# Score matmuls of two neighbouring heads alternate between row groups and PSUM banks

## The edit

The function that issued one head's scores now issues those of two neighbouring heads: for each tile and part, first the matmul of the even head, then that of the odd one, which lies in the next row group and goes to the other bank. One semaphore increment by 2 follows the last matmul. The pair is issued in even turns only, behind the transposes instead of ahead of them, for heads h + 4 and h + 5, and it waits until the masks of all heads up to h + 3 have been added. The stage begins with the pairs of heads 0, 1 and 2, 3 instead of heads 0, 1 and 2. The programs of the other engines are the same.

```diff
-            def scores(b, h, first=False):
-                r, m = h % 4 * PAD0, h % H // 4
+            def score_pair(b, h, first=False):
                 if not first:
-                    pe.wait_ge(s_masked, b * H + h - 1)
+                    pe.wait_ge(s_masked, b * H + h)
                 for t in range(TPB):
                     for hl in range(2):
-                        ins = pe.matmul(s_p[h % 2][:, t * S:(t + 1) * S], qT[r:r + PAD0, m, t * P:(t + 1) * P],
-                                        kT[r:r + PAD0, hl, m], start=(hl == 0), stop=(hl == 1))
-                ins.then_inc(s_ps, 1)
+                        for g in (h, h + 1):
+                            r, m = g % 4 * PAD0, g % H // 4
+                            ins = pe.matmul(s_p[g % 2][:, t * S:(t + 1) * S], qT[r:r + PAD0, m, t * P:(t + 1) * P],
+                                            kT[r:r + PAD0, hl, m], start=(hl == 0), stop=(hl == 1))
+                ins.then_inc(s_ps, 2)
...
                 for h in range(H):
-                    if h + 3 < H or not last:
-                        if h + 3 == H:
+                    turn(b, h)
+                    if h % 2 == 0 and (h + 4 < H or not last):
+                        if h + 4 == H:
                             pe.wait_ge(kq_ready, (b + 1) * M0 + 1)
-                        scores(b, h + 3)
-                    turn(b, h)
+                        score_pair(b, h + 4)
...
-            scores(0, 0, first=True)
-            scores(0, 1, first=True)
-            scores(0, 2)
+            score_pair(0, 0, first=True)
+            score_pair(0, 2)
```

## The program it belongs to

```python
q = _split_heads(query @ Wq + bq)
k = _split_heads(key @ Wk + bk)
v = _split_heads(value @ Wv + bv)
scores = jnp.einsum('bhqd,bhkd->bhqk', q, k) / jnp.sqrt(jnp.float32(DK))
scores = jnp.where(mask[:, None, :, :] == 0, jnp.float32(-1000000000.0), scores)
p_attn = jax.nn.softmax(scores, axis=-1)
x = jnp.einsum('bhqk,bhkd->bhqd', p_attn, v)
...
return x @ Wo + bo
```

## Baseline

| what | value |
|---|---|
| median of three executions | 2786.53 us (2784.69 to 2793.1) |
| profiled execution, its own time | 2784.96 us |
| span of that profile | 2783.1 us |
| PE busy, share of the span | 2288.3 us (82%) |
| DVE / ACT / POOL busy, share of the span | 53% / 40% / 22% |
| PE busy from 175 to 220 us (inside the stage) | 40.86 of 45 us |
| DVE / ACT / POOL busy in the same 45 us | 27.24 / 25.35 / 16.16 us |
| granted TensorE clock in the same 45 us | 0.96 |

### One profiled run, no edit

How to read it: one execution, slowest core, us unless ns; L and a number is a source line. 1 busy time by engine, 2 the same in 40 slices (tenths; PEclk the granted TensorE clock), 3 DMA queues, 4 the chain that set the end, 5 groups by cost and what they waited for, 6 DMA issues and landing times. The chain is left out here.

```text
span 2783.1 us, 43352 instructions
## 1 busy us (share of the span) xinstructions
PE 2288.3 (82%) x14260; PEld 1939.7 (70%) x14260; DVE 1465.5 (53%) x3133; ACT 1120.9 (40%) x2654; POOL 610.5 (22%) x522
## 2 busy tenths in 40 slices
PE   6999997454999998999997998969999864945991
PEld 4655664223899998999996886758998763834781
DVE  5555554886555554556554512664444333454452
ACT  4555554333555555555552153312333211220450
POOL 2333332003111112111110000026112423015414
PEclk9999998666999999999998999979999986975996
DMA  4000001002000000000002501012122212001423
GB/s 159 12 8 11 8 4 40 0 0 70 9 4 8 4 4 24 5 8 4 4 0 101 178 0 38 15 38 104 36 105 71 95 40 86 30 24 68 146 83 102
DMA packets 57575, 121.23 MB, mean 44 GB/s; under 512 B 10732, under 2 KB 36349, under 8 KB 54406
## 3 DMA queue, kind: packets, MB, share of 16 engines
q1 hardware_dynamic: 30310, 84.02, 8.8%
q10 hardware_dynamic: 21024, 19.15, 2.2%
q0 software_dynamic: 6144, 16.79, 1.9%
HBM read 94.23 MB, written 25.69 MB: 43 GB/s over the span
## 5 line engine op out<-in xcount | busy, mean ns | idle before, releaser
L885 DVE TENSOR_REDUCE c_negmax<-bank 128x1 f32<-128x512 f32 x256 | 176.3, 691 | 226.6 <-PE bank L1075 223.2
L128 PEld LDWEIGHTS bank<-c_v,c_probsT 128*128 128x128 f32 x2048 | 264.7, 191 | 25.7 <-DVE c_probsT L897 7.1
L128 PE MATMUL bank<-c_v,c_probsT 128*128 128x64 f32 x2048 | 258.9, 269 | 0.3 <-ACT c_probsT L1001 0.2
L984 ACT ACTIVATE c_probs<-bank,c_negmax 128x512 f32<-128x512 f32 x256 | 176.2, 688 | 150.2 <-DVE c_negmax L885 123.8
L829 POOL CAST c_q<-c_q 64x512 fp32r<-64x512 f32 x128 | 78.7, 615 | 580.1 <-DVE c_q L875 532.4
L240 POOL TENSOR_TENSOR a_probs<-a_probs,a_rsums 128x512 f32<-128x512 f32 x128 | 134.0, 1047 | 289.6 <-DVE a_rsums L298 289.6
L1075 PE MATMUL bank<-c_k,c_q 128*128 128x512 f32 x512 | 182.2, 437 | 0.0
L113 POOL TENSOR_TENSOR rstd<-var,minus_half 128x2 f32<-128x2 f32 (+2 forms) x34 | 35.8, 1052 | 642.8 <-DVE var L101 642.8
L1084 PE MATMUL bank<-ident,c_probs 128*128 128x128 f32 x1024 | 156.0, 275 | 4.8 <-ACT c_probs L984 4.8
L365 ACT ACTIVATE a_probs<-a_sm,a_negmax 128x256 f32<-128x256 f32 x256 | 127.9, 504 | 61.5 <-DVE a_negmax L294 61.2
L128 PE MATMUL bank<-a_probsT,a_v 128*32 128x256 f32 x512 | 142.5, 408 | 0.0
(11 more groups left out here) (483 smaller groups left out, 6335.0 us busy)
## 6 DMA issues: line engine op xcount, KB each, us to landing
f_w_stage<-in_L_w SPq DMA_DIRECT2D x8, 2176.0 KB, 8.3
d_pieces<-in_L_tw SPq DMA_DIRECT2D x32, 512.0 KB, 4.3
h_w_stage<-in_L_w SPq DMA_DIRECT2D x8, 1024.0 KB, 5.7
x_sorted<-zero SPq DMA_DIRECT2D x1, 4992.0 KB, 22.6
y_sorted<-h_y ACTq DMA_DIRECT2D x39, 128.0 KB, 1.7
y_sorted<-f_y ACTq DMA_DIRECT2D x38, 128.0 KB, 1.7
h_xs<-x_sorted ACTq DMA_DIRECT2D x35, 128.0 KB, 2.1
f_xs<-x_sorted ACTq DMA_DIRECT2D x34, 128.0 KB, 2.0
```

The source lines that it names most:

```text
L128: ins = pe.matmul(out, lhsT[k], rhs[k], start=(k == 0), stop=(k == n - 1))
L885: dve.tensor_reduce(negmax[:, u % 2:u % 2 + 1], s_p[u % 2][:], AX.X, ALU.max, negate=True).then_inc(max_ready, 1)
L984: act.activation(probs[:, u % 2], s_p[u % 2][:], ACT.Exp, bias=negmax[:, u % 2:u % 2 + 1], accum_out=sums[:, u % TPB, h:h + 1]).then_inc(e ...
```

## Forecast, written ahead of the run

TensorE was taken to bound steady turns, the softmax chain a batch's start. Net losses of 2.1 us side by side, or about 6.7 queued, in seven batches gave 2802 or 2833 us; predicted 2804, range 2777 to 2832.

## On the chip

The edit hardly moved the run time (+0.35%).

| what | before | after |
|---|---|---|
| median of 12 executions each, us | 2786.57 (2780.62 to 2800.08) | 2797.47 (2792.06 to 2802.86) |
| ratio after / before, 95% interval | | 1.0035 [1.0018, 1.0052] |
| profiled execution, its own time / span, us | 2784.96 / 2783.1 | 2792.06 / 2790.2 |
| last output projection of the stage begins, us | 466.04 | 475.94 |

The change costs 10.9 us by the medians. It all lies in the attention stage: in the two profiles that stage ends 9.9 us later, and what follows takes no longer (2783.1 - 466.0 = 2317.1 us, then 2790.2 - 475.9 = 2314.3 us).

What follows compares the result with a forecast made beforehand.

Steps and rivals of the forecast that it cites:

- The price of a pair: In a batch, two heads' scores cost 0.66 us side by side, saving 4.0 per batch, or up to 1.32 queued.
- The new wait: Behind a projection, the pair of heads 10, 11 waits for head 9's mask: a stall near 1.8 us, before 0.2.
- The start of a batch: Scores issued before the softmax-chain wait, 3.17 us ahead of head 2's transposes, cost nothing, before or after.
- The smaller waits: Net 0.9 us after the third projection, 1.3 after the input's transposes, 0.5 for a slow-clock pair at the batch's start.
- the stall of before: Behind a projection, the kernel before already stalled 0.2 us where the pair would now stall near 1.8.
- The sum per batch: Stalls of about 6.1 us against 4.0 saved side by side: net loss 2.1 us in each of seven batches.
- The last batch: The loss was counted only in seven batches projecting for a next one; the faster outcome gave the last about 5 us.
- the faster case: Groups side by side, only half the stalls: each batch gains 1 us, the last about 5; 2774 us, faster chance 0.27.
- The rival: In the stage, earlier scores start masks earlier, so only half the stalls come: 2774 us; chance of faster 0.27.

## Review

### Why the prediction was right

The main cause: score matmuls of two heads now cost TensorE what one head's cost, and that saves about 3.9 us in each of the seven batches that project for a next one. But the pairs wait for masks that VectorE adds late. With smaller waits this costs 5.6 us a batch, and a lower granted clock behind the waits adds to the loss. Over the whole stage TensorE spends 44.9 us less on score matmuls and waits 47.0 us longer for masks, of which some 13 us cost nothing. With VectorE's splitting of the projections moved behind the mask, and nothing else altered, the changed kernel takes 2751.93 us instead of 2797.47, while the same move leaves the kernel before at 2776.65 us, with an interval (0.9955 to 1.0019) that holds no change. The direction came out right by little: the ratio is 1.0035, where the prediction counted up to 0.3% as no change, and its interval (1.0018 to 1.0052) reaches below that.

- **The price of a pair.** The prediction gave two bounds for the scores of two heads, 0.66 us if two row groups work side by side and 1.32 if they queue, and took the first as likelier. It is 0.67 us. With all eight matmuls in one row group a pair took 1.14 us and the kernel 2826.37 us; that shows the mechanism, and also that queuing costs less than the upper bound: four more matmuls added 0.48 us, 0.12 each, and not another 0.66.
- **The new wait.** The prediction said that a pair behind the transposes of head 6 must wait for the mask of head 9, which VectorE adds behind the split, 3.96 us after the start of head 5's transposes, so that TensorE stands still for near 1.8 us. The trace has 3.91 and 1.79 us, behind two projections of each batch but the last. With the pair issued one turn later, so that its mask has mostly been added when TensorE reaches it, the wait in front of score matmuls fell from 48.8 to 2.5 us and the kernel took 2763.84 us.
- **The start of a batch.** The prediction said that scores issued ahead of the wait for the softmax chain cost nothing, before or after. From a batch's output projection to the next batch's head 2 transposes it takes 11.92 us in both kernels (143.69 to 155.61 before, 148.15 to 160.07 after), though the kernel after waits 1.86 us for a mask in that stretch.
- **The smaller waits.** Expected 0.9 us behind the second projection; 0.67 for the softmax chain and 0.19 for the mask came. Expected 1.3 behind the input's transposes; mostly 0.99 came. Expected 0.5 for a pair at the slow clock at the batch's start; it is 0.48: such a pair takes 1.15 us to the start of what follows, against 0.67. The 0.2 us put for the stall of before was the idle time of the weight loads (0.22); the matmuls lost 0.09, three times a batch.
- **The sum per batch.** Expected was a net loss of 2.1 us in each of the seven batches that project for a next one. From head 2's transposes in one batch to the same in a later one, five batches took 279.03 us before (379.62 - 100.59) and 289.45 after (392.90 - 103.45): 55.8 and 57.9 us a batch, 2.1 apart. That it fits so closely is in part luck. The stalls make 5.9 us less the 0.3 of before, 5.6, where 6.1 was put. Less the 3.9 us that pairs save that is 1.7, and a batch whose clock stays up shows 1.6: 44.70 us from head 2's transposes to the output projection (103.45 to 148.15), against 43.10 before (100.59 to 143.69). A term was missing, the clock: in five of the seven batches TensorE falls to its lower level behind the first of the 1.79 us stalls, and the stretch from that pair to the next wait takes about 1.5 us longer (10.81 us, 175.77 to 186.58, instead of 9.24, 118.80 to 128.04). What hides part of this term is that one of the five batches of before took 47.36 us (320.33 to 367.69) in that profile and not 43.1, with a granted clock of 0.50 from 320 to 333 us.
- **The last batch.** The sum left it out, though the sentence on the faster case had it gaining about 5 us. It projects nothing, so it has no split to wait for. From head 1's transposes to the output projection it took 33.89 us before (466.04 - 432.15) and 29.89 after (475.94 - 446.05): 4.0 us less, as 11 single heads became 5 pairs. Seven times 2.1 less 4.0 is 10.7 us; the medians differ by 10.9. The forecast of 2804 us was 6.5 us too high: 4.0 us are this term, and 2 us that the forecast was put above the 2802 of its own sum.
- **The rival.** It would have needed that only half the stalls come because earlier scores start the masks earlier. They came in full: the mask of head 9 stands behind the split, and by the trace it ends 3.91 us after head 5's transposes begin, against 3.96 before, though its scores had been made earlier.

### What to carry to other kernels

Two heads whose operands lie in different row groups had their small matmuls for the price of one here, issued together (0.67 us, where one head took 0.66). Grouping them makes the consumer hand back two buffers at once, so look at what stands in the consumer's in-order program ahead of the last of those reads, and move that (here one turn of VectorE's split) before the group is made; in this kernel that turned a loss of 10.9 us into a gain of 32.9 (2784.79 - 2751.93).

### What was not expected of the hardware

Alternating the two heads' matmuls changed nothing that the runs resolve. Issued four and four, a pair took the same 0.67 us, with two of its matmuls under way at once 0.01 us after its start, and the kernel took 2798.69 us. The Trainium skill (TensorE: Matmul & The Clock Gate, Part 3) states that matmuls start and end strictly in program order. By that rule the odd head could not have started before the even head's fourth matmul. The trace does not agree, if the build kept the order of the source; its records do not name the head, so where the order changed is not shown. What the same part says of matmuls in distinct row groups running concurrently, the trace bears out: 0.67 us against 1.14 in a single row group.

A wait of 1.79 us, in which the granted clock still stands at 1.00, is followed in most batches by a stretch at 0.50, and in some not (behind the wait that ends at 118.80 us it is not). What decides between them these runs do not show.
